# Cross attention: a second raw context buffer in the space of dead weights, and a one-operand last step of the softmax bias

## The diff under test

A second feature major buffer `ctR1` and a second buffer for the first third of the token major context, `cnR1`, are put where the weights of U_A lie, which are dead once U_A is done. Batches 0, 1, 2, 4 and 6 of the feature major context go through the old buffer, 3, 5 and 7 through the new one; the first third of the token major context goes through the new buffer in batches 2, 4 and 6. The feature major loads are issued one batch further ahead. The load of U_F's weights, whose split tiles use the same place, moves from before the loop into it, behind the loads of its fourth turn, and their split waits until the last context there has been used. In `cross_max`, the last step takes a column `cscaled` = SCALE * `cshift`, made once before the loop, and adds the column `smx` to it as the per-partition scalar of a tensor_scalar, in the place of a scalar_tensor_tensor that reads `cshift` and `smx` as tensors.

```diff
...
         be3b = sb("be3b", "R5", 2048, [P, D])
         glog = sb("glog", "R5", 4096, [2 * NE, N])
         outb = sb("outb", "R5", 8192, [T, B, D])
-        ctR = sb("ctR", "R6", 0, [P, KC, M])
+        ctR = [sb("ctR0", "R6", 0, [P, KC, M]), sb("ctR1", "W", 0, [P, KC, M])]
         cnR = sb("cnR", "R6", KC * M * 4, [P, MC, D])
+        cnR1 = sb("cnR1", "W", KC * M * 4, [P, 2, D])
         wat = [("W", 0), ("W", 16384), ("R6", 0), ("R5", 8192)]
         WH = [sb("WH%d" % i, r, o, [P, KC, D], F32R) for i, (r, o) in enumerate(wat)]
         WL = [sb("WL%d" % i, r, o + 8192, [P, KC, D], F32R) for i, (r, o) in enumerate(wat)]
...
         ssum = small("ssum", [T, B])
         srec = small("srec", [T, B])
         cshift = small("cshift", [T, B])
+        cscaled = small("cscaled", [T, B])
         gl, gtop, gexp = [sb(name, "R5", o, [T, B, NE]) for name, o in (("gl", 7296), ("gtop", 7552), ("gexp", 7808))]
         gsm = small("gsm", [T, 8, B])
         assert off[0] <= 2976, off[0]
...
         wk_loaded = sem("wk_loaded")
         consts_loaded = sem("consts_loaded")
         weights_loaded = sem("weights_loaded")
-        ct_loaded = [sem("ct_loaded0"), sem("ct_loaded1")]
+        ct_loaded = [[sem("ct_loaded%d%d" % (r, i)) for i in range(2)] for r in range(2)]
         cn_loaded = [sem("cn_loaded0"), sem("cn_loaded1"), sem("cn_loaded2")]
+        cn1_loaded = sem("cn1_loaded")
         xres_loaded = sem("xres_loaded")
         gb_loaded = sem("gb_loaded")
         stored = sem("stored")
...
 
             return t[b // HB][:, :, b % HB * T:(b % HB + 1) * T]
 
+        def ct_place(b):
+
+            return (1, b // 2 - 1) if b >= 3 and b % 2 else (0, b if b < 3 else b // 2 + 1)
+
+        def ct_prior(b):
+
+            return b - 1 if b < 3 else None if b == 3 else b - 2
+
+        def raw_ct(b, i):
+
+            return ctR[ct_place(b)[0]][:, 2 * i:2 * i + 2, :]
+
+        def wait_ct_loaded(eng, b, i):
+
+            r, n = ct_place(b)
+            eng.wait_ge(ct_loaded[r][i], 16 * (n + 1))
+
+        def in_cn1(b, i):
+
+            return i == 0 and b >= 2 and b % 2 == 0
+
+        def raw_cn(b, i):
+
+            return cnR1[:, :, :] if in_cn1(b, i) else cnR[:, 2 * i:2 * i + 2, :]
+
+        def wait_cn_loaded(eng, b, i):
+
+            if in_cn1(b, i):
+                eng.wait_ge(cn1_loaded, 16 * (b // 2))
+            elif i == 0:
+                eng.wait_ge(cn_loaded[0], 16 * ((b if b < 2 else (b + 1) // 2) + 1))
+            else:
+                eng.wait_ge(cn_loaded[i], (16 if i < 2 else 48) * (b + 1))
+
         def wait_w_low(eng, n, k):
 
             if n == U_VO:
...
 
             def load_ct(b):
                 for i in range(2):
-                    if b >= 1:
-                        sp.wait_ge(ct_low, 2 * (b - 1) + i + 1)
-                    sp.dma_start(ctR[:, 2 * i:2 * i + 2, :],
+                    if b == 3:
+                        sp.wait_ge(gemm_done, gemm_through(U_A))
+                    elif b >= 1:
+                        sp.wait_ge(ct_low, 2 * ct_prior(b) + i + 1)
+                    sp.dma_start(raw_ct(b, i),
                                  ctxt[b, 2 * P * i:2 * P * (i + 1), :].rearrange("(k p) m -> p k m", p=P)
-                                 ).then_inc(ct_loaded[i], 16)
+                                 ).then_inc(ct_loaded[ct_place(b)[0]][i], 16)
 
             def load_cn(b):
                 if b == 0:
                     wait_w_low(sp, U_K, KC // 2 - 1)
                     wait_w_low(sp, U_K, KC - 1)
                 for i in range(3):
-                    if b >= 1:
+                    if i == 0 and b == 2:
+                        sp.wait_ge(gemm_done, gemm_through(U_A))
+                    elif i == 0 and b >= 3:
+                        wait_cn_low(sp, b - 2, i)
+                    elif b >= 1:
                         wait_cn_low(sp, b - 1, i)
                     if b == 0 and i == 2:
                         sp.wait_ge(pads_set, 1)
                     full = 2 if i < 2 else 1
-                    sp.dma_start(cnR[:, 2 * i:2 * i + full, :],
+                    sp.dma_start(raw_cn(b, i)[:, 0:full, :],
                                  ctxn[b, 2 * P * i:2 * P * i + full * P, :].rearrange("(c p) d -> p c d", p=P)
-                                 ).then_inc(cn_loaded[i], 16)
+                                 ).then_inc(cn1_loaded if in_cn1(b, i) else cn_loaded[i], 16)
                     if i == 2:
                         rows = (MC - 1) * P
                         sp.dma_start(cnR[0:MLA, MC - 1, :], ctxn[b, rows:rows + MLA, :]).then_inc(cn_loaded[i], 16)
...
             load_weights(U_CV)
             load_cn(1)
             load_ct(2)
-            load_weights(U_F)
             load_ct(3)
+            load_ct(4)
             for b in range(B):
                 if b + 2 < B:
                     load_cn(b + 2)
-                if b + 4 < B:
-                    load_ct(b + 4)
+                if b + 5 < B:
+                    load_ct(b + 5)
+                if b == 3:
+                    load_weights(U_F)
 
             load_weights(U_F + 1)
             load_weights(U_F + 2)
...
 
             def split_cn(b, i):
                 pool.wait_ge(cn_high, 3 * b + i + 1)
-                pool.tensor_tensor(cnL[:, 2 * i:2 * i + 2, :], cnR[:, 2 * i:2 * i + 2, :],
+                pool.tensor_tensor(cnL[:, 2 * i:2 * i + 2, :], raw_cn(b, i),
                                    raw(cnH[:, 2 * i:2 * i + 2, :]), ALU.subtract).then_inc(cn_low_pool, 1)
 
             def split_o(k):
...
                     act.wait_ge(wk_loaded, 16)
                 elif k == 0:
                     act.wait_ge(weights_loaded, 16 * LOADED.index(n))
+                if k == 0 and n == U_F:
+                    act.wait_ge(ct_low, 2 * B)
+                    wait_cn_low(act, B - 2, 0)
                 if k == 0 and BEFORE[n] is not None:
                     act.wait_ge(gemm_done, gemm_through(BEFORE[n]))
                 elif k == 0 and SLOT[n] == 2:
...
                 act.activation(WH[SLOT[n]][:, k, :], raw_weights[:, k, :], ACT.Copy).then_inc(w_high, 1)
 
             def split_ct(b, i):
-                act.wait_ge(ct_loaded[i], 16 * (b + 1))
+                wait_ct_loaded(act, b, i)
                 if b == 1:
                     act.wait_ge(to_feat, 16)
                 if b >= 2:
                     act.wait_ge(c_scores, b - 1)
-                act.activation(ctH[b % 2][:, 2 * i:2 * i + 2, 0:M], ctR[:, 2 * i:2 * i + 2, :],
-                               ACT.Copy).then_inc(ct_high, 1)
+                act.activation(ctH[b % 2][:, 2 * i:2 * i + 2, 0:M], raw_ct(b, i), ACT.Copy).then_inc(ct_high, 1)
 
             def split_cn(b, i):
-                act.wait_ge(cn_loaded[i], (16 if i < 2 else 48) * (b + 1))
+                wait_cn_loaded(act, b, i)
                 if b >= 1:
                     act.wait_ge(c_chunk, MC * (b - 1) + 2 * i + 2)
-                act.activation(cnH[:, 2 * i:2 * i + 2, :], cnR[:, 2 * i:2 * i + 2, :],
-                               ACT.Copy).then_inc(cn_high, 1)
+                act.activation(cnH[:, 2 * i:2 * i + 2, :], raw_cn(b, i), ACT.Copy).then_inc(cn_high, 1)
 
             def unit(n, h, groups=range(KC)):
                 for e in groups:
...
 
             def split_ct(b, i):
                 dve.wait_ge(ct_high, 2 * b + i + 1)
-                dve.tensor_tensor(ctL[b % 2][:, 2 * i:2 * i + 2, 0:M], ctR[:, 2 * i:2 * i + 2, :],
+                dve.tensor_tensor(ctL[b % 2][:, 2 * i:2 * i + 2, 0:M], raw_ct(b, i),
                                   raw(ctH[b % 2][:, 2 * i:2 * i + 2, 0:M]), ALU.subtract).then_inc(ct_low, 1)
 
             def split_cn(b, i):
                 dve.wait_ge(cn_high, 3 * b + i + 1)
-                dve.tensor_tensor(cnL[:, 2 * i:2 * i + 2, :], cnR[:, 2 * i:2 * i + 2, :],
+                dve.tensor_tensor(cnL[:, 2 * i:2 * i + 2, :], raw_cn(b, i),
                                   raw(cnH[:, 2 * i:2 * i + 2, :]), ALU.subtract).then_inc(cn_low, 1)
 
             def unit(n, h, groups=range(KC)):
...
                 settle(dve.tensor_reduce(smx[:, b:b + 1], ps[0:T, 4:6, 0:MH], AX.XY, ALU.max))
                 settle(dve.tensor_scalar(smx[:, b:b + 1], smx[:, b:b + 1], cshift[:, b:b + 1], -SCALE, ALU.add,
                                          ALU.mult))
-                dve.scalar_tensor_tensor(out=snb[:, b:b + 1], in0=cshift[:, b:b + 1], scalar=SCALE,
-                                         in1=smx[:, b:b + 1], op0=ALU.mult, op1=ALU.add).then_inc(c_max, 1)
+                dve.tensor_scalar(snb[:, b:b + 1], cscaled[:, b:b + 1], smx[:, b:b + 1], None,
+                                  ALU.add).then_inc(c_max, 1)
 
             def cross_probT(b):
                 dve.wait_ge(c_probT_high, b + 1)
...
             dve.wait_ge(c_col, 1)
             dve.tensor_copy(cshift[:, :], ps[0:T, 6, 0:B]).then_inc(c_col_sb, 1)
             dve.wait_ge(c_col_sb, 1)
```

(1 more changed line is left out.)

## What the kernel has to compute

```python
def _L0_xattn_ref(tgt, memory, ...):          # tgt (8, 100, 512), memory (8, 722, 512), fp32
    ...                                       # self attention, residual, layer norm
    q1 = x @ wq.T + bq
    k2 = memory @ wk.T + bk
    v2 = memory @ wv.T + bv
    cscores = jnp.einsum('btd,bmd->btm', q1, k2) / jnp.sqrt(jnp.float32(DKQ))
    ca = jnp.einsum('btm,bmd->btd', jax.nn.softmax(cscores, axis=-1), v2)
    x = _ln(x + ca, g2, be2)
    ff = jax.nn.relu(x @ w1.T + b1) @ w2.T + b2
    return _ln(x + ff, g3, be3)

x = x + _L0_xattn_ref(_layernorm(x), ctx_1024, ...)
x = x + _L0_ffn_ref(_layernorm(x), ...)       # mixture of experts with shared weights: a second feed-forward
```

## The kernel as it stood

| what | before |
|---|---|
| median of three runs | 523.11 us |
| profiled execution: its time, its span | 523.1 us, 521.3 us |
| busy share of the span: PE, DVE, ACT, POOL | 98%, 71%, 45%, 26% |
| busy in 150 to 165 us (of 15.00): PE, DVE, ACT, POOL; DMA share | 15.00, 13.37, 13.02, 3.10 us; 0.96 |
| busy in 180 to 195 us (of 15.00): PE, DVE, ACT, POOL; DMA share | 15.00, 13.47, 13.08, 3.12 us; 0.69 |
| last bias step, L1647, eight times: shortest, median, longest | 159, 556, 720 ns |
| ScalarE idle for `ctR` loads from 130 to 330 us | 0.8 us, 2 times, longest 0.5 us |
| TensorE idle, put down to a wait, from 140 to 320 us | 0.7 us |

### One profiled run, no edit

One profiled execution on the slowest core, in us unless ns is written; L12 is line 12 of the kernel. 1 busy time (PEld: TensorE's weight loads), 2 busy tenths in 40 slices (PEclk: granted clock), 3 DMA queues, 4 the chain that ended last, 5 costly groups with the idle time before them and its releaser, 6 DMA issues.

```text
span 521.3 us, 7635 instructions
## 1 busy us (share of the span) xinstructions
PE 510.3 (98%) x2970; PEld 487.6 (94%) x2970; DVE 369.6 (71%) x630; ACT 233.6 (45%) x408; POOL 137.1 (26%) x112
## 2 busy tenths in 40 slices
PE   8899999999999999999999999999999999999997
PEld 7799999889988888999999999999999899999996
DVE  3753779886689896686579779468585387496645
ACT  2853542464588986255644334205525524151210
POOL 2430530014013124255504009005341531210000
PEclk9999999999999999999999999999999999999999
DMA  8951122031579962203702240201220022202004
GB/s 229 339 193 58 59 82 80 1 113 38 202 236 318 334 227 95 81 14 127 167 24 80 82 161 1 81 1 58 104 82 2 0 82 80 82 0 82 2 0 127
DMA packets 18444, 53.76 MB, mean 103 GB/s; under 512 B 1640, under 2 KB 2440, under 8 KB 15848
## 3 DMA queue, kind: packets, MB, share of 16 engines
q1 hardware_dynamic: 18348, 53.20, 31.0%
q10 hardware_dynamic: 60, 0.07, 0.1%
HBM read 51.63 MB, written 1.64 MB: 102 GB/s over the span
## 4 chain that ended last, share of the span: by engine, by line
PE 74%; DVE 14%; ACT 4%; DMA 3%; issue 3%; SPq 1%; POOL 0%; DVEq 0%; ACTq 0%
PE ps L693 15%; PE ps L695 15%; PE ps L694 15%; PE ps L738 3%; PE ps L737 3%; PE ps L736 3%; PE ps L792 3%; DMA WR<-wts_in 2%; PE ps L931 2%; PE ps L933 2%; PE ps L932 2%; PE ps L766 2%; DMA tok<-x_in 2%; PE ps L905 2%; PE ps L907 2%
## 5 line engine op out<-in xcount | busy, mean ns | idle before, releaser
L693 PE MATMUL ps<-AH,WH 128*128 128x400 f32 x284 | 98.8, 348 | 0.9 <-DVE AL L1432 0.7
L695 PE MATMUL ps<-AH,WL 128*128 128x400 f32 x284 | 98.0, 345 | 0.0
L694 PE MATMUL ps<-AL,WH 128*128 128x400 f32 x284 | 97.9, 345 | 0.0
L693 PE MATMUL ps<-XH,WH 128*128 128x400 f32 x224 | 78.5, 350 | 1.7 <-DVE acc L1453 0.9
L695 PE MATMUL ps<-XH,WL 128*128 128x400 f32 x224 | 77.3, 345 | 0.0
L694 PE MATMUL ps<-XL,WH 128*128 128x400 f32 x224 | 77.2, 345 | 0.0
L559 POOL TENSOR_TENSOR WL<-WR,WH 128x512 fp32r<-128x512 f32 x34 | 46.4, 1395 | 63.5 <-ACT WH L1089 63.5
L693 PEld LDWEIGHTS ps<-AH,WH 128*128 128x128 f32 x284 | 53.3, 188 | 2.5 <-DVE AL L1432 2.3
L694 PEld LDWEIGHTS ps<-AL,WH 128*128 128x128 f32 x284 | 53.4, 188 | 0.0
L695 PEld LDWEIGHTS ps<-AH,WL 128*128 128x128 f32 x284 | 53.4, 188 | 0.0
L693 PEld LDWEIGHTS ps<-XH,WH 128*128 128x128 f32 x224 | 42.1, 188 | 4.0 <-DVE acc L1453 1.2
(11 more groups left out here) (242 smaller groups left out, 1122.8 us busy)
## 6 DMA issues: line engine op xcount, KB each, us to landing
WR<-wts_in SPq DMA_DIRECT2D x19, 1024.0 KB, 4.8
ctR<-ctxt_in SPq DMA_DIRECT2D x16, 722.0 KB, 5.0
cnR<-ctxn_in SPq DMA_DIRECT2D x16, 512.0 KB, 5.0
cnR<-ctxn_in SPq DMA_DIRECT2D x8, 256.0 KB
tok<-x_in SPq DMA_DIRECT2D x4, 384.0 KB, 10.3
tok<-x_in SPq DMA_DIRECT2D x1, 1536.0 KB
cnR<-ctxn_in SPq DMA_DIRECT2D x8, 160.0 KB
VR<-wvo_in SPq DMA_DIRECT2D x4, 256.0 KB, 6.1
```

Of the source, the lines that this page charges most:

```text
L693: pe.matmul(dst, wh, half(mh, h, k), start=(k == 0), stop=False)
L694: pe.matmul(dst, wh, half(ml, h, k), start=False, stop=False)
L695: mm = pe.matmul(dst, wl, half(mh, h, k), start=False, stop=(k == KC - 1))
```

## Timing with the edit

About level: a run takes 0.19% less time than it did.

The changed kernel took 522.26 us (median of 20 runs, 521.11 to 522.97) against 523.23 us (20 runs, 522.3 to 524.34) for the kernel before: a ratio of 0.9981 (0.9973 to 0.9988), or 0.97 us.

A forecast was written before the change was run, and what follows sets the result against it. TensorE's dense turn, 8.97 us against 9.13, bounds the gain at 6 x 0.16 = 1.0 us of 523.11. It gets back 0.45 us surely plus part of the other 0.5, 0.7 in all: 522.4 us, range 521.4 to 523.3.

The forecast's parts named there:

- The loop can give back 1.0 us, six times the 0.16 us between a turn and its dense work: Batch loop: TensorE sets the pace; six turns of 9.13 us against 8.97 us dense leave 1.0 us of 523.11.
- The old bias step ends with GpSimd, the one-operand form will not: Last softmax bias step: new form takes about 159 ns, not 0.72 us, so ScalarE's exponential starts some 0.5 us earlier.
- The next subtraction of two tensors will stand behind GpSimd in its turn, paid from VectorE's idle time: VectorE after the bias step: its subtraction may wait for GpSimd; its 0.75 us idle wait shrinks by the same 0.5 us.
- The way to a slower kernel that the prediction named: Loop: GpSimd's 2.4 us subtractions start just ahead of VectorE's, 0.4 us in each of six turns: 525.5 us; slower, chance 0.10.
- The second buffer removes only ScalarE's small waits for loads, 0.8 us in all, mostly off TensorE's path: Feature major context in the loop: arrives one batch earlier, removing only ScalarE's small waits, 0.8 us, mostly off TensorE's path.
- 0.45 us surely from the first three turns, a part of the rest: TensorE's turns: 0.45 us back where VectorE pressed (27.36 against 26.91 us), plus part of the other 0.5 us: 0.7 us.
- The weights of the first feed-forward unit, loaded inside the loop, and the scaling ahead of it are hidden: Load in the fourth turn, split after the seventh, and one added scaling before the loop: all should hide.

## Review

### Why the prediction was right, and which step was wrong

**The main cause.** In the kernel before, TensorE's turns were paced by a ring of the other engines, and a second limit, the reload of the single raw buffers, stood close behind it. The ring runs from ScalarE's exponential over its work up to the high part of the last third of the token major context, on to GpSimd's subtraction for the low part, to VectorE's last bias step, and back to the exponential. In the trace before:

```profile
169.27 0.86 ACT L1233 ACTIVATE prob<-ps,snb 100x722 f32<-100x722 f32 x1 [1.06 <-DVE snb L1647]
...
174.83 1.07 ACT L1104 ACTIVATE cnH<-cnR 128x1024 fp32r<-128x1024 f32 x1
...
175.97 2.41 POOL L564 TENSOR_TENSOR cnL<-cnR,cnH 128x1024 fp32r<-128x1024 f32 x1 [6.75 <-ACT cnH L1104]
...
177.83 0.56 DVE L1647 SCALAR_TENSOR_TENSOR snb<-cshift,smx 100x1 f32<-100x1 f32 x1
...
178.43 0.87 ACT L1233 ACTIVATE prob<-ps,snb 100x722 f32<-100x722 f32 x1 [1.20 <-DVE snb L1647]
```

Once around is 178.43 - 169.27 = 9.16 us, against 8.97 us of dense TensorE work in a turn. The bias step closed the ring because, with two tensor operands, it did not end before GpSimd's subtraction did: 178.39 against 178.38 us. With one tensor operand it took 0.21 us whatever GpSimd did. The second limit is the reload: for the feature major buffer, high part 1.4 us, low part 1.7 us and load over 6 us, 9.3 to 9.8 us from load to load where it was on the chain.

With the new bias step and single buffers the kernel was not measurably faster (ratios of 0.9998 and 0.9991), and ScalarE waited 6.5 us for loads in both traces, against 0.8 us before; with the second buffers and the old bias step ScalarE waited for none, and the ratio was 0.9999. Together they gave 0.9981, and six turns fell from 54.79 to 53.85 us. The buffers were needed with GpSimd's subtraction at its full length: where that was cut from 2.4 to 0.32 us instead, with the old bias step and single buffers, the ratio was already 0.9983 and ScalarE waited 2.6 us for loads. The cut also frees the last third's buffer some 2.1 us earlier and leaves VectorE's next subtraction unheld; which of these made the loads cost less there was not tried.

**Point by point.**

- *The loop can give back 1.0 us, six times the 0.16 us between a turn and its dense work.* Right: 522.4 us was forecast and 522.26 us measured; the whole change gained 0.97 us in time, 0.94 us in those six turns, and left 8.975 us a turn against 8.97. This bound, taken from starts in the chain, is what made the forecast hold, though TensorE was shown as busy throughout. In the chain before, the lost time of the last three turns stands mostly in the first piece of each attend block, 0.35 to 0.39 us where the others take 0.23.
- *The old bias step ends with GpSimd, the one-operand form will not.* Right: 214 to 216 ns all eight times, where the shortest old one, 159 ns, had been taken as the size. With GpSimd cut to 0.32 us the old form took 158 to 161 ns too, and a plain addition of two tensors still ended at GpSimd's end (177.70 against 177.69 us). The Trainium skill, page "SBUF — State Buffer", section "Who interferes with whom", says that a VectorE instruction with two SBUF inputs contends with a GpSimd instruction that reads SBUF, that the shared ports are an exclusive lock, and that issue order decides who blocks; the ends of the old step and of GpSimd's subtraction agree with it to 0.02 us.
- *The next subtraction of two tensors will stand behind GpSimd in its turn, paid from VectorE's idle time.* Right: it took 1.74 to 2.16 us in place of 1.66, and the idle time before the second half fell from 0.75 us to between 0.25 and 0.67 us. The way to a slower kernel that the prediction named, GpSimd's subtraction running ahead of VectorE's two-tensor one, happened and was absorbed.
- *The second buffer removes only ScalarE's small waits for loads, 0.8 us in all, mostly off TensorE's path.* Wrong. The 0.8 us of the profile before told what the loads cost at 9.13 us a turn, not what they would cost at 8.97. A dense turn leaves 8.97 - 1.4 - 1.7 = 5.9 us for the load, and on the chain of the bias step alone the loads took 6.2 to 6.7 us. With two buffers a load has a whole turn more. By the prediction's account the bias step alone would have brought nearly all of the gain; it brought none that could be measured, and the forecast came true because the change held the second buffers as well. In that part it was luck. Cutting the feature major loads to a quarter, with the new bias step and single buffers, did as much as the buffers: from the first probability transposes to the last attended transposes the loop then took 76.24 us, against 76.25 with the whole change. But that also lightened the traffic of the token major loads, one of which (7.8 us) stands on the chain of each trace of the bias step alone, so the feature major buffer is not shown to be the only one that mattered. "Double-buffer for performance", says the Trainium skill, page "Trainium Kernel Development and Optimization", section "Best Practices"; the runs agree with a condition: here the second buffers brought nothing measurable (0.9999) until the other ring was open.
- *0.45 us surely from the first three turns, a part of the rest.* Undersized: 0.7 us was forecast and 0.97 us measured. The last three turns, where the chain of waits showed TensorE alone, were paced by the ring through GpSimd: they took 9.14 us each, and the exponentials in them followed each other by 9.14 to 9.16 us.
- *The weights of the first feed-forward unit, loaded inside the loop, and the scaling ahead of it are hidden.* Right as far as the traces show it. The kernels with the scaling came to the loop at 135.12 to 136.73 us, those without it at 135.28 to 136.06. The load was issued at 180.00 us and the split started at 204.89 us, right behind the work before it:

```profile
180.00 0.35 SPq L502 DMA_DIRECT2D WR<-wts_in  x1
...
204.48 0.51 ACT L1300 ACTIVATE AH<-ps 128x400 fp32r<-128x400 f32 x1 [2.96 <-PE ps L988]
204.89 2.18 ACT L1137 ACTIVATE WH<-WR 128x512 fp32r<-128x512 f32 x4
```

**What stays open.** One trace of each kernel shows one execution, and the single-buffer loop is not the same each time: a kernel with the rings and buffers of before, its last bias step a plain addition of two tensors, took 78.13 us from the first probability transposes to the last attended transposes, where the kernel before took 77.18. The two traces of the bias step alone are longer than before by 1.3 and 1.4 us, while its times are not; they come from executions of 524.79 and 523.94 us, against medians of 523.34 and 523.22, so their 6.5 us of load waits may be more than is usual. Its second time interval, down to 0.9977, alone would not rule out the gain of the whole change; its first, from 0.9985, does. The bound of 1.0 us rests on one trace too: with short loads the gain was 1.5 us, 1.0 to 2.5 by its interval. Nor was it tried what the second token major buffer is worth by itself, or why the median feature major load took 5.0 us to land before and 5.7 to 5.8 us in the kernels with either half of the change.

### What to carry to other kernels

An engine that is shown as busy throughout can still be paced by others: compare the time from turn to turn with a dense turn, then look for the ring of engines whose round takes just that long, across handovers that are no semaphore, like an instruction that ends with another engine's. When one ring is opened, work out the round of the next, with loads and buffer reuse at the new, shorter turn; a wait that is small or hidden today is no measure of it. Two edits that each bring nothing measurable can bring the whole gain together, so judge them together before one is dropped.

### What the runs showed of the hardware that was not expected

- The addition of two [100, 1] columns, 159 ns by itself, took up to 1,464 ns beside GpSimd's subtraction (it ended at 197.53 us, GpSimd at 197.52); the form with one tensor operand and a per-partition scalar took 212 to 217 ns every time in every kernel that had it.
- VectorE's subtraction with one input from PSUM did not collide: in the kernel with the second buffers and the old bias step it ran from 175.35 to 176.12 us across the start of GpSimd's subtraction at 175.36 us, and neither was longer than usual (0.77 and 2.40 us).
